# The first stage of a two-layer latent attention kernel: another order of weight loads and products, and two probability copies exchanged between engines

**Trace summary.** One profiled execution on the slowest core, in us unless ns is written; L12 is line 12 of the kernel. 1 busy time (PEld: TensorE's weight loads), 2 busy tenths in 40 slices (PEclk: granted clock), 3 DMA queues, 4 the chain that ended last, 5 costly groups with the idle time before them and its releaser, 6 DMA issues.

```text
span 349.9 us, 5408 instructions
## 1 busy us (share of the span) xinstructions
PE 338.2 (97%) x2213; PEld 219.8 (63%) x2215; DVE 152.3 (44%) x330; ACT 97.0 (28%) x198; POOL 39.3 (11%) x78
## 2 busy tenths in 40 slices
PE   8898999999999999999999999999999999999997
PEld 6797889999988566655443434434366556544455
DVE  2117587777772135654212211321276355653221
ACT  1010334666665002323222221312112125210110
POOL 1006000000000020041000000000048300102110
PEclk9999999999999999999999999999999999999999
DMA  7999999940002500025799998999989910000000
GB/s 232 425 421 450 418 422 431 422 167 2 0 2 74 227 0 2 0 63 239 278 409 367 359 426 360 359 394 435 426 318 420 433 66 1 2 0 0 0 2 30
DMA packets 7800, 79.43 MB, mean 227 GB/s; under 512 B 992, under 2 KB 1760, under 8 KB 2912
## 3 DMA queue, kind: packets, MB, share of 16 engines
q1 hardware_dynamic: 7776, 79.09, 55.4%
HBM read 78.82 MB, written 0.26 MB: 226 GB/s over the span
## 4 chain that ended last, share of the span: by engine, by line
PE 85%; DMA 6%; DVE 4%; SPq 2%; ACT 1%; issue 1%
PE ps L1460 12%; PE ps L1633 10%; PE ps L1203 8%; PE ps L1177 8%; DMA ra<-in_wq 6%; PE ps L1488 5%; PE ps L1507 4%; PE ps L1278 4%; PE ps L1443 3%; PE ps L1557 3%; PE ps L1499 2%; PE ps L1329 2%; PE ps L1421 2%; PE ps L1349 1%; PE ps L1654 1%; PE ps L1471 1%
## 5 line engine op out<-in xcount | busy, mean ns | idle before, releaser
L1460 PE MATMUL ps<-rd,ra 128*64 128x384 f32 x256 | 44.4, 489 | 0.1
L1177 PE MATMUL ps<-rd 128*128 128x128 f32 x256 | 36.3, 276 | 0.3 <-DVE ra L769 0.3
L1460 PEld LDWEIGHTS ps<-rd,ra 128*64 128x64 f32 x256 | 18.0, 137 | 26.5 <-issue 25.6
L1177 PEld LDWEIGHTS ps<-rd 128*128 128x128 f32 x256 | 32.9, 194 | 0.6 <-issue 0.5
L928 DVE SCALAR_TENSOR_TENSOR ra<-ra,ps 128x192 f32<-128x192 f32 x16 | 5.7, 354 | 59.4 <-ACT ra L604 59.4
L1203 PE MATMUL ps<-rd,ra 128*128 128x129 f32 x256 | 31.3, 274 | 0.0
L1203 PEld LDWEIGHTS ps<-rd,ra 128*128 128x128 f32 x256 | 29.8, 191 | 0.0
L1633 PE MATMUL ps<-rd,xnT 128*128 128x512 f32 x64 | 28.0, 593 | 0.0
L604 ACT ACTIVATE ra<-ps 128x192 f32<-128x192 f32 x16 | 5.3, 331 | 65.9 <-PE ps L1460 65.9
L1077 PE MATMUL ps<-ones 128*128 128x256 bf16 x146 | 22.1, 295 | 1.0 <-POOL ones L392 1.0
L757 DVE TENSOR_REDUCE xn<-ps 128x128 f32<-128x512 f32 x32 | 21.8, 680 | 2.1 <-PE ps L1177 2.1
(11 more groups left out here) (269 smaller groups left out, 494.6 us busy)
## 6 DMA issues: line engine op xcount, KB each, us to landing
rd<-in_ring SPq DMA_DIRECT2D x8, 2560.0 KB, 8.7
rd<-in_ring SPq DMA_DIRECT2D x8, 2048.0 KB, 8.5
rd<-in_f1gu SPq DMA_DIRECT2D x8, 1024.0 KB, 14.1
rb<-in_wb SPq DMA_DIRECT2D x1, 5120.0 KB, 35.3
ra<-in_e SPq DMA_DIRECT2D x2, 2560.0 KB, 16.9
rb<-in_b SPq DMA_DIRECT2D x1, 5120.0 KB, 21.3
ra<-in_wr SPq DMA_DIRECT2D x4, 1152.0 KB, 16.0
ra<-in_wq SPq DMA_DIRECT2D x3, 1024.0 KB, 15.7
```

The costliest lines, as they stand in the source:

```text
L1177: ins = pe.matmul(ps[:, 2 * (u % 2) + j // 4, P * (j % 4):P * (j % 4) + P], kvT[:, u % 2, P * j:P * j + P], rows, start=True, stop=True)
L1460: ins = pe.matmul(ps[CAP * e:CAP * e + CAP, 2 + p % 2, 0:2 * I0].rearrange("p (g n) -> p g n", g=2), moe_xq[q % 2][:, c, CAP * e4:CAP * e4 ...
```

**Starting point.**

- runs (us): 351.45, 352.39, 350.31; median 351.45
- the profiled execution: 351.68 us, of which the span from first to last instruction is 349.9 us
- busy, share of span: PE 97%, PEld 63%, DVE 44%, ACT 28%, POOL 11%
- the chain that ended last, shares by engine: PE 85%, DMA 6%, DVE 4%, SPq 2%, ACT 1%, issue 1%
- step 1 in the span: 0 to about 127 us; its unit loop from about 42 us
- step 4 in the span: about 256 to 276 us
- DMA, busy tenths in 40 slices of 8.75 us: 7999999940002500025799998999989910000000

**Reference program.**

```python
q_hk = (ln(x) @ Wq.T).reshape(b, s, H, K)                       # H=16, K=128
q_big = einsum('bshk,hkq->bshq', q_hk, w_kc_q)                  # q: 384
kv_rope = kv_c * cos + rotate_half(kv_c) * sin                  # (2, 1024, 128)
q_r = einsum('bshq,hqr->bhsr', q_big, W_qr)                     # r: 64
k_r = einsum('bld,hdr->bhlr', kv_rope, W_kr)
attn = softmax(einsum('bhsr,bhlr->bhsl', q_r, k_r))
ctx_c = einsum('bhsl,bld->bhsd', attn, kv_rope)
out = einsum('bhsd,hkd->bhsk', ctx_c, w_kc_kv).reshape(b, s, H * K) @ Wo.T
```

**Patch.** The loads change order: query weights of group 1 and rank weights 0 and 1 come ahead of `wkr`; all query weights come ahead of rank weights 2 and 3; of the constants only the identity is loaded at the head, the rest behind `ctx64`. TensorE's list in step 1 is rewritten around that: two query blocks first, rank products 1 and 3 cut in two halves (`pairs`) around key products and the first maximum, unit 0 taken out of the loop. Group 3's latent queries go to bank 7 and come behind the first context products. VectorE computes the sine products of batch 0 itself, and the mask cast moves from the head of its list into the unit loop. A filler of three products is gone. In step 4 ScalarE makes both exponentials before its copy, which is now bank 1's; VectorE copies bank 0; there are four fewer filler products.

```diff
@@ SyncE
-            sp.dma_start(cst[:, :], consts_d).then_inc(ld_const, 16)
+            sp.dma_start(cst[:, 0:P], consts_d[:, 0:P]).then_inc(ld_const, 16)
...
+            query_weights(1)
             rank_weights(0)
+            rank_weights(1)
             sp.dma_start(rd[:, 11264:12288], wkr_d).then_inc(ld_kr, 16)
-            for g in range(1, 3):
-                query_weights(g)
-                rank_weights(g)
+            query_weights(2)
             sp.dma_start(rd[:, 0:2048], ctx_d).then_inc(ld_ctx, 16)
             sp.dma_start(rd[:, 2048:3072], rope_d).then_inc(ld_ctx, 16)
             query_weights(3)
+            rank_weights(2)
             rank_weights(3)
             sp.dma_start(ctx64[:, :], ctx64_d).then_inc(ld_c64, 16)
+            sp.dma_start(cst[:, P:K_N], consts_d[:, P:K_N]).then_inc(ld_c64, 16)
@@ GpSimd: sine products of batch 1 only
-            for b in range(B):
-                for half in range(2):
...
+            for half in range(2):
+                ins = pool.tensor_tensor(*rope_operands(1, half), ALU.mult)
+            ins.then_inc(rope_swap, 1)
@@ ScalarE, step 4
                 else:
-                    probT_even_copy(0)
                     exp_bank(1)
+                    probT_copy_by_act(1)
@@ VectorE
-            dve.tensor_copy(maskb[:, :, :], maskf.unsqueeze(1).broadcast_to([P, 8, S])).then_inc(consts_ready, 1)
             at_copy(0)
             bw_copy(0)
+            at_copy(1)
             qk_copy(0)
-            at_copy(1)
             bw_copy(1)
+            dve.wait_ge(ld_ctx, 2 * 16)
+            for half in range(2):
+                ins = dve.tensor_tensor(*rope_operands(0, half), ALU.mult)
+            link(ins)
+            rope_cosines(0)
+            rope_sum(0)
+            rope_cosines(1)
+            dve.wait_ge(rope_swap, 1)
+            rope_sum(1)
             at_copy(2)
             qk_copy(1)
             bw_copy(2)
-            dve.wait_ge(ld_ctx, 2 * 16)
-            rope(0)
-            rope(1)
-            at_copy(3)
-            qk_copy(2)
...
             partial_max(0, 0)
-            for u in range(UNITS):
+            partial_max(0, 1)
+            qk_copy(2)
+            row_max(0)
+            at_copy(GROUPS - 1)
+            subtract_max(0)
+            partial_max(1, 0)
+            for u in range(1, UNITS):
                 partial_max(u, 1)
-                if u == 0:
+                if u == 1:
                     bw_copy(GROUPS - 1)
+                    dve.wait_ge(c64T_ps, 1)
+                    dve.tensor_copy(ctx64T[:, :], ps[:, 7, 0:P]).then_inc(c64T_ready, 1)
                 if u >= 2:
                     ctx_reciprocal(u - 2)
                 row_max(u)
                 if u + 1 < UNITS:
                     partial_max(u + 1, 0)
                 subtract_max(u)
-                if u == 0:
+                if u == 1:
                     qk_copy(GROUPS - 1)
-                    dve.wait_ge(c64T_ps, 1)
-                    dve.tensor_copy(ctx64T[:, :], ps[:, 7, 0:P]).then_inc(c64T_ready, 1)
+                if u == 3:
+                    dve.wait_ge(ld_c64, 2 * 16)
+                    dve.tensor_copy(maskb[:, :, :], maskf.unsqueeze(1).broadcast_to([P, 8, S])).then_inc(consts_ready, 1)
@@ VectorE, step 4
-                probT_odd_copy(1)
+                probT_copy_by_dve(1 if a == 0 else 0)
@@ TensorE
             def partial_max_transposes(u):
                 pe.wait_ge(max_done, 3 * u + 2)
-                if u == 0:
-                    pe.wait_ge(bw_sb, GROUPS)
+                if u < 2:
+                    pe.wait_ge(bw_sb, GROUPS - 1 + u)
...
             x_transposes(0)
             queries(0)
+            queries(1)
             qrk_products(0)
-            keep_clock(3)
+            qrk_products(1, (0,))
             qkw_products(0)
-            queries(1)
+            qrk_products(1, (1,))
             latent_queries(0)
-            qrk_products(1)
+            qkw_products(1)
             queries(2)
-            qkw_products(1)
-            qrk_products(2)
             latent_queries(1)
-            qkw_products(2)
             queries(3)
             context_transposes(0)
-            qrk_products(3)
+            qrk_products(2)
             context_transposes(1)
+            qkw_products(2)
+            score_blocks(0, 0, J)
+            context_transposes(2)
             latent_queries(2)
-            context_transposes(2)
             context_transposes(3)
-            score_blocks(0, 0, J)
-            qkw_products(GROUPS - 1)
-            for u in range(UNITS):
+            partial_max_transposes(0)
+            qrk_products(3, (0,))
+            max_broadcast(0)
+            qrk_products(3, (1,))
+            score_blocks(1, 0, J)
+            qkw_products(3)
+            pe.wait_ge(kvT_sb, GROUPS)
+            pe.wait_ge(ld_c64, 2 * 16)
+            pe.transpose(ps[:, 7, 0:P], ctx64[:, :], ident).then_inc(c64T_ps, 1)
+            for u in range(1, UNITS):
...
-                if u == 0:
-                    latent_queries(GROUPS - 1)
-                    pe.wait_ge(kvT_sb, GROUPS)
-                    pe.wait_ge(ld_c64, 16)
-                    pe.transpose(ps[:, 7, 0:P], ctx64[:, :], ident).then_inc(c64T_ps, 1)
                 if u >= 2:
                     result_transpose(u - 2)
-                if u >= 1:
-                    context_products(u - 1)
+                context_products(u - 1)
+                if u == 1:
+                    latent_queries(GROUPS - 1)
@@ TensorE, step 4
                     if a == 1:
-                        keep_clock(7, 1)
+                        keep_clock(7 - 2 * m, 1)
...
-                    if m in (0, 3):
+                    if a == 0 and m in (0, 3):
                         keep_clock(2, 1)
```

More of the change, by code:

```diff
@@ L297, in build, with rope_operands @@
             sem, ("fg_ps", "fu_ps", "fth", "fh", "fhT_ps", "fhT_sb", "fm_done", "fmT_ps", "fmT_sb", "fo_ps"))
+        def rope_operands(b, half):
+            dst = rope_tmp[b][:, :, 64 * half:64 * half + 64].rearrange("p j (i two) -> p j i two", two=2)
+            src = ctxr[:, b, :, 64 - 64 * half:128 - 64 * half].rearrange("p j (i two) -> p j i two", two=2)
+            return dst, src, rope_sin[:, :, 32 * half:32 * half + 32].unsqueeze(3).broadcast_to([P, J, 32, 2])
         def downs_of(p):
@@ L470, in kvT_copy, with query_copy @@
                 act.activation(dst, ps[:, 7, :], ACT.Copy).then_inc(kvT_sb, 1)
-            for g in range(GROUPS):
+            def query_copy(g):
                 act.wait_ge(q_ps, g + 1)
@@ L475, in _ @@
                                ACT.Copy).then_inc(q_sb, 1)
+            for g in range(GROUPS):
+                query_copy(g)
             for g in range(GROUPS):
@@ L573, in attention @@
                     exp_bank(2)
-                    probT_even_copy(0)
+                    probT_copy_by_act(0)
                     exp_bank(3)
-                    probT_even_copy(2)
+                    probT_copy_by_act(2)
                 else:
-                    probT_even_copy(0)
                     exp_bank(1)
+                    probT_copy_by_act(1)
                 act.wait_ge(aoT_ps[a], 1)
@@ L707, in _, with rope_cosines @@
             dve.tensor_scalar(xn[:, :], x[:, :], mv[:, 0:1], rstd, ALU.subtract, ALU.mult).then_inc(xn_ready, 1)
-            def rope(b):
+            def rope_cosines(b):
                 pairs = lambda t: t.rearrange("p j (i two) -> p j i two", two=2)
@@ L860, in attention, with probT_copy_by_dve @@
                                       ALU.subtract).then_inc(asub[a], 1)
-                def probT_odd_copy(m):
+                def probT_copy_by_dve(m):
                     dve.wait_ge(at2_ps[a], m + 1)
@@ L1101, in residual, with qrk_products @@
                 pe.matmul(ps[:, bank, :], ident, x[:, :], start=first, stop=False)
-            def qrk_products(g):
+            def qrk_products(g, pairs=(0, 1)):
                 pe.wait_ge(ld_r[g], 16)
@@ L1107, in qrk_products @@
                     pe.wait_ge(at_sb, g - 1)
-                for j in range(2):
+                for j in pairs:
                     for c in range(KQ):
@@ L1113, in qrk_products @@
                                             wkcq(g)[:, h, c, :], start=(c == 0), stop=(c == KQ - 1))
-                ins.then_inc(at_ps, 1)
+                if pairs[-1] == 1:
+                    ins.then_inc(at_ps, 1)
             def queries(g):
@@ L1148, in qkw_products @@
                     pe.wait_ge(bw_sb, g)
+                if g == GROUPS - 1:
+                    pe.wait_ge(max_sb, 1)
                 for j in range(2):
@@ L1160, in latent_queries @@
                     pe.wait_ge(qk_sb, g)
+                if g == GROUPS - 1:
+                    pe.wait_ge(c64T_ready, 1)
                 for h in range(4):
-                    ins = pe.matmul(ps[:, 6, h * P:(h + 1) * P], qkw[:, 4 * g + h, :], qT_x[:, 4 * g + h, :],
```

(9 more changed lines are left out.)

10 lines of the change are left out of this document (5 added, 5 removed).

**Outcome.** Change in run time: -0.67%.

The changed kernel took 349.21 us (median of nine runs, 348.18 to 350.06) beside 351.45 us for the kernel before (nine runs, 350.18 to 354.10): ratio 0.9933, 95% interval 0.9907 to 0.9958. The profiled execution took 350.06 us, span 348.3, and was the slowest of the nine.

A forecast was written before the change was run, and what follows sets the result against it. TensorE held 85% of the chain, with step 1 set by the landing of query weights 3. Step 1's 1.9 us plus step 4's 0.7 gave 2.6 off 351.68: 349.1, or 348.9 for a median; range 346.9 to 351.3.

The forecast's parts named there:

- The landing: Step 1: query weights 3 land at 27.1 us instead of 31.03; the other end worked out was 27.8.
- the 0.68 us: Old landing of query weights 3: 3.19 us behind rope where the pace gives 2.51; excess taken as belonging to that moment.
- The price of a later wkr: Step 1: wkr lands at 18.35; TensorE is ready at 26.2 and waits 0.9 us for query weights 3.
- The distance: From that landing to the mark (unit 2's transposes of partial maxima): 20.67 + 2.15 - 1.15 + 1.0 = 22.67 us.
- the dear one: Added wait of unit 2's transposes, behind VectorE's copy of group 3's latent queries and a maximum: 1.0, or 0.8 us.
- The cheap one: Added wait of unit 1's transposes for bw_copy of group 3, whose bank they overwrite: 0.4, or 0.2 us.
- The edits at nothing: Rotation, mask cast, dropped filler, later e0 and expert loads, and the rest of the constants: all expected to cost nothing.
- The rotation: Step 1, after rope: first sum ready at 5.1 us, needed by the first context transposes at 6.2, so hidden.
- Step 4: Second exponential gains 0.63 us without the copy ahead, the copy swap 0.09 more; 0.7 us taken.
- (1): Rival, step 1: added waits absent and weights come by 26.2; 4.5 us off, 347.0; chance 0.15.
- (2): Rival, step 1: query weights 3 do not come forward, since issue order is not promised; 352.7 us; chance 0.10.
- (3): Rival: early mark given back in the unit loop, or later weights and doubled waits; 1.4 to 1.7 back, 350.4; chance 0.20.

The follow-up runs named there:

- e4: The changed kernel with the weights of step 1 loaded in the order of before, constants still cut in two: 352.35 us, ratio 1.0037.
- e7: The changed kernel with loads in the old order, constants still cut, plus 20 filler products between query blocks 0 and 1: 352.40 us, ratio 1.0041.
- e8: The changed kernel itself, measured a second time beside other programs: 348.52 us, ratio 0.9914 to the kernel before.
- e6: The changed kernel with latent queries 3 ahead of the context products and query weights 3 loaded in two halves: 347.58 us, ratio 0.9892.
- e3: The changed kernel with the last latent queries in turn 1 ahead of the context products: 347.39 us, ratio 0.9885.
- e12: On e6, GpSimd waits for the rotation's first sum, and VectorE makes two copies ahead of the second sum: 347.37 us, ratio 0.9894.
- e9: The changed kernel with the rotation as before, all four sine products on GpSimd, batch 0 first: 349.23 us, ratio 0.9938.
- e1: The kernel before with only the step 4 exchange of probability copies and four fewer fillers there: 350.44 us beside 350.99, ratio 0.9974.
- e2: The changed kernel with the step 4 exchange undone: 349.58 us, ratio 0.9958 to the kernel before.
- e5: The changed kernel with the first 512 KB of the wb load issued ahead of query weights 3: 350.30 us, ratio 0.9979.

**Why the prediction was right.**

Predicted 348.9 us; measured 349.21 and, the second time, 348.52. The mechanism was the one forecast: an earlier landing, a longer distance, and step 4 beside them. That the number came so close is in part luck, since its errors took each other away. In the profiled execution (349.1 forecast, 350.06 measured) the landing was 1.3 us later than forecast and the distance 0.4 us shorter. For the two medians the ledger gives an estimate: the time less 1.8 us of launch, 297.6 and 22.3 leaves a landing at 27.5 and 26.8.

- **The landing.** Predicted 27.1. The five profiled executions with the order of the change and whole query weights 3, without the extra load, landed at 28.44, 27.31, 26.10, 26.87 and 27.30, mean 27.2; the four with the old order (e4 and e7 with the constants already cut) at 31.03, 30.31, 31.24 and 30.58, mean 30.8. The gain of 3.6 us lies between the two ends worked out (27.8 and 27.1), but the reason for taking 27.1 did not hold.
- **What lies behind the landing.** In the stored traces the semaphore of each load rises in sixteen steps, and TensorE's wait ends with the last of them (28.39 and 28.44 us in the first execution). For query weights 3 the middle of the sixteen stood at 24.9 to 26.0 in the five executions, mean 25.3, and at 27.9 to 28.8 in the four, mean 28.3: 3.0 us, which is what the bytes taken away are worth at the pace of the forecast (3.23, or 2.82 without the constants). The last step came 0.84 to 3.11 us behind the middle in the new order and 2.19 to 2.97 in the old; the other 0.6 us of the gain is the difference of these lags, and so few executions don't show that the order causes it. The slow end of the old landing was such a lag as well: in the kernel before it grew from 1.40 us at query weights 2 to 2.19 at query weights 3, in e4, with the same order, it did not (2.95 and 2.97). So the 0.68 us belonged neither to the load nor to the moment. The range of 2.3 us among the five is there before `wkr` lands: from the start of the block that waits for it to block 3 it is 8.63 to 8.65 us in each, which is also why the wait in front of block 3 hardly moved (0.66 to 0.69). Why the last step lags is not settled here.
- **The price of a later wkr.** It was put at 18.35 and a wait of 0.9 us in front of query weights 3. Measured: 18.66 in e8 and 19.79 in the first execution, and 0.69 and 0.68. `wkr` is indeed the second limit behind the query weights, as e6 showed by its 7.80 us (predicted 7.85).
- **The distance.** Predicted 22.67, measured 22.30 in all executions of that order of work. Of the two added waits the dear one measured 0.78 (0.8 on the footing of the sum), for the reason given: e3 put work between and it went. The cheap one (0.2) did not come. The remaining 0.17 us has no row of its own.
- **The edits at nothing.** The mask cast was hidden: the period around it is 4.07 in e3 (52.31 to 56.38). It took 0.42 us there; the 0.69 of the forecast was the price of a copy, while the trace of before has the cast itself:

```profile
L737 DVE CAST maskb<-cst 128x512 bf16<-128x512 f32 x1 | 0.4, 419 | 0.0
```

- **The rotation** was hidden too, but longer than costed: the first sum 5.6 us after `rope` (30.32 + 1.23 - 25.93) against 5.1 and a limit of 6.2. The step that sized the slowed stretch failed there: VectorE's own work up to its cosine is 2.52 us (e12) and took 4.35 beside GpSimd, 1.8 more, where the sum had 1.4. GpSimd's two products grew as well, to 3.16 us from the 2.32 of two undisturbed ones. The Trainium skill (SBUF — State Buffer, "Who interferes with whom") calls the port pair that the two engines share an exclusive lock. An estimate by that rule, with the work of both end to end, is 2.32 + 3.65 = 6.0 us for the first sum. The trace, at 5.6, lies between, nearer the lock, and at 8.0 us the second sum was not late for the copy behind it: that copy still waited 0.28 us for TensorE.
- **The filler** of three products was dropped because the gaps to come would be no longer than 1.25 us. They were: TensorE waited 1.80 and 0.48 us there in the first execution. In the fifteen runs of the change the mean granted clock stayed at 0.999 or above, so it cost nothing; but in e12, with the same head of the list, the clock fell behind this gap, for 1.6 us of work.
- **What the prediction left out:** with the old division of the sines, rank product 2's copy would have come 0.47 us late (e9). Moving two of them to VectorE is thus no edit at nothing but, by that one trace, 0.4 us of the change's gain, inside the measured distance.
- **Step 4.** 0.7 predicted, 0.7 in the trace, 0.9 (0.4 to 1.4) by the runs of e1. The second exponential starts 0.73 us after the start of the subtraction instead of 1.34, where the forecast had 0.63 of gain for it.
- **The rivals.** (1) did not come: the dear wait was there, and even where query weights 3 landed at 26.10 (e2) TensorE waited 0.69 us for them, for `wkr` was early too. (2), that the order of issue is not kept, did not come either: in every stored trace the large loads of step 1 landed in the order of issue (query weights 2, `rope`, query weights 3 and rank weights 2 at 22.14, 25.91, 28.39 and 31.19 in the first execution). (Of the three loads that the forecast named for this, the one at 27.84 is `rope`, which is half as large as the other two.) e4 has its price had it come: +1.3 us, as worked out, though by luck, for the distance had grown by 1.64 and not by 2.0. (3), the loop, gave nothing back: 297.5 or 297.6 us from the mark to the end in every kernel with the new step 4.

**What to carry to other kernels.**

When a stage waits for loads, write it as one landing plus a distance, and cost a new order of work in both: the change gained 3.6 us of landing, 3.0 of it by the bytes that no longer stood in front, and paid 1.6 of distance. A load brought forward is worth no more than the gap to the next limit (here `wkr` and the rotation, within 0.7 us), so look for that one first; where two engines share a piece of work, check whether what is wanted first is ready sooner with one of them still (3.8 us instead of 5.6 here).

**What was not expected of the hardware.**

The granted clock fell to the 1.2 GHz level after waits of TensorE for loads, and the length of the wait did not decide it: after 1.86 us (e1), 3.63 (e4), and 1.23 with 0.49 (e12) it fell; after 1.80 with 0.48 (the change), 1.95 (e5) and 1.83 (e7) it stayed at 2.4 GHz. Each fall costs 1.6 us of work (5.47 for 3.84), which counts only where no later wait covers it: e4's mean clock was 0.99 to 0.995 in eleven of twelve runs, e7's in four, and their medians are 352.35 and 352.40.
